# Root on ScalarE, 16-bit scaled weights and three product buffers in a fused adapter and feed-forward kernel

### What does this kernel compute?

```python
def activation_quant(x):
    scale = 127.0 / jnp.clip(jnp.max(jnp.abs(x), axis=-1, keepdims=True), EPS, None)
    return jnp.clip(jnp.round(x * scale), -128.0, 127.0) / scale
def weight_quant(w):
    scale = 1.0 / jnp.clip(jnp.mean(jnp.abs(w)), EPS, None)
    return jnp.clip(jnp.round(w * scale), -1.0, 1.0) / scale
def subln(x, g):
    var = jnp.mean(jnp.square(x), axis=-1, keepdims=True)
    return x * jax.lax.rsqrt(var + LN_EPS) * g

y = x @ W.T + scaling[idx] * ((x @ A[idx].T) @ B[idx].T)        # tile's adapter
gate = bit_linear(y, w_gate)                                    # bit_linear: both sides quantized
up = bit_linear(y, w_up)
activated = subln(up * jnp.square(jax.nn.relu(gate)), subln_weight)
out = x + bit_linear(activated, w_down)
```

### What does the change do?

The root of the sum of squares is taken on ACT, as a Sqrt, instead of on POOL as a power. The scaled weights are written as 16-bit integers into another tile (`ffn_near`) and clipped from there. `prod`, `prod_g` and `z_q` get a third buffer, and `times_norm(t)` waits for z of tile t - 3. Work is dealt out anew: POOL does four of the six weight scalings (none before; ACT one instead of three, DVE one instead of three), five of six clips, one of two `own_rows`, the square of tile 7 and the rounded z of all tiles but the last; ACT no longer rounds z of tiles 12 and 14, does 7 `keep_q1` instead of 10, 12 `round_y` instead of 15, and 13 `keep_q2` and one half instead of 10; DVE does 9 `keep_q1` instead of 6, 4 `round_y` instead of 1, and 2 `keep_q2` and one half instead of 5 and two halves. The order of calls on ACT, DVE, POOL and TensorE is new throughout, some waits move into the helpers, and TensorE's eleven transposes ahead of the first gate become seven.

```diff
-        prod = ring("prod", 2, [P, I + 2])
-        prod_g = ring("prod_g", 2, [P, I])
-        z_q = ring("z_q", 2, [P, I])
+        prod = ring("prod", 3, [P, I + 2])
+        prod_g = ring("prod_g", 3, [P, I])
+        z_q = ring("z_q", 3, [P, I])
...
         def _(pool):
+            def own_rows(e):
+                nc.gpsimd.tensor_scalar(a_par[:, e, :], a_rows, s_par[:, e:e + 1], 1.0, ALU.mult, ALU.mult).then_inc(s_apar, 1)
+            def scale_weights(n, h):
+                nc.gpsimd.tensor_scalar(ffn_near[n][h][:].bitcast(I16), ffn_raw[n][h][:], w_inv[:, n:n + 1], 1.0, ALU.mult,
+                                        ALU.mult).then_inc(s_mul[n][h], 1)
             def clip(n, h):
-                nc.gpsimd.tensor_scalar(dst, ffn_raw[n][h][:].bitcast(I32), 1.0, -1.0, ALU.min, ALU.max).then_inc(s_clip[n][h], 1)
+                nc.gpsimd.tensor_scalar(dst, ffn_near[n][h][:].bitcast(I16), 1.0, -1.0, ALU.min, ALU.max).then_inc(s_clip[n][h], 1)
+            def square_relu(t):
+                pool.wait_ge(s_relu, t + 1)
+                nc.gpsimd.tensor_tensor(at(square, t)[:], at(relu, t)[:], at(relu, t)[:], ALU.mult).then_inc(s_square, 1)
             def times_norm(t):
-                if t >= 2:
-                    pool.wait_ge(s_zq, t - 1)
+                if t >= 3:
+                    pool.wait_ge(s_zq, t - 2)
-            def norm_root(t):
-                if t != LAST:
-                    pool.wait_ge(s_sq, t + 1)
-                nc.gpsimd.tensor_tensor(at(norm, t)[:], at(sum_sq, t)[:], half[:], ALU.pow).then_inc(s_norm, 1)
...
             times_norm(8)
-            round_z(7)
-            norm_root(8)
+            round_z(6)
             pool.wait_ge(s_prod, 10)
             times_norm(9)
+            round_z(7)
...
         def _(act):
             def scale_weights(n, h):
-                nc.scalar.activation(ffn_raw[n][h][:].bitcast(I32), ffn_raw[n][h][:], ACT.Identity,
+                nc.scalar.activation(ffn_near[n][h][:].bitcast(I16), ffn_raw[n][h][:], ACT.Identity,
                                      scale=w_inv[:, n:n + 1]).then_inc(s_mul[n][h], 1)
-            def round_z(t):
-                act.wait_ge(s_zscale, t + 1)
+            def norm_root(t):
+                nc.scalar.activation(at(norm, t)[:], at(sum_sq, t)[:], ACT.Sqrt).then_inc(s_norm, 1)
+            def keep_q2_half(h):
...
-            nc.scalar.activation(table_in[:], half[:], ACT.Identity)
+            nc.scalar.activation(table_in[:], half[:], ACT.Sqrt)
...
+            act.wait_ge(s_sq, 9)
+            norm_root(8)
             square_relu(10)
-            keep_q2(6)
+            relu_gate(11)
+            keep_q2(5)
...
         def _(dve):
             def scale_weights(n, h):
-                nc.vector.tensor_scalar(ffn_raw[n][h][:].bitcast(I32), ffn_raw[n][h][:], w_inv[:, n:n + 1], None,
+                nc.vector.tensor_scalar(ffn_near[n][h][:].bitcast(I16), ffn_raw[n][h][:], w_inv[:, n:n + 1], None,
                                         ALU.mult).then_inc(s_mul[n][h], 1)
+            def clip(n, h):
...
             product(12)
+            finish(6)
+            scale_out(7)
+            keep_q1(14)
...
         def _(pe):
-            stay_warm(gate_ps, 11)
+            stay_warm(gate_ps, 7)
```

More of the change, by code:

```diff
@@ L257, in times_norm_half @@
                                         ALU.mult).then_inc(s_last["prodg"][h], 1)
+            pool.wait_ge(s_second, 16)
+            pool.wait_ge(s_spar, 1)
+            own_rows(0)
+            pool.wait_ge(s_winv, 1)
+            scale_weights(0, 1)
             pool.wait_ge(s_mul[0][1], 1)
@@ L262, in _ @@
             clip(0, 0)
+            pool.wait_ge(s_winv, 2)
+            scale_weights(1, 1)
             pool.wait_ge(s_mul[1][0], 1)
             clip(1, 0)
[L265 to L268, removed]
+            pool.wait_ge(s_winv, 3)
+            scale_weights(2, 0)
+            scale_weights(2, 1)
             pool.wait_ge(s_prod, 1)
@@ L271, in _ @@
             times_norm(0)
-            norm_root(0)
+            pool.wait_ge(s_mul[2][0], 1)
+            clip(2, 0)
             pool.wait_ge(s_prod, 2)
             times_norm(1)
-            norm_root(1)
-            round_z(0)
             pool.wait_ge(s_mul[2][1], 1)
@@ L421, in _ @@
             sum_abs(2, 1)
+            keep_q1(1)
             relu_gate(0)
             square_relu(0)
-            round_y(2)
             relu_gate(1)
@@ L434, in _ @@
             sum_squares(1)
-            scale_weights(2, 1)
+            relu_gate(3)
+            act.wait_ge(s_sq, 2)
+            norm_root(1)
+            square_relu(3)
             round_y(5)
-            relu_gate(3)
-            act.wait_ge(s_prod, 3)
             sum_squares(2)
-            square_relu(3)
+            relu_gate(4)
+            act.wait_ge(s_sq, 3)
+            norm_root(2)
+            square_relu(4)
             round_y(6)
[L442 to L445, removed]
+            relu_gate(5)
             sum_squares(3)
[L447 to L450, removed]
+            square_relu(5)
+            keep_q2(0)
+            relu_gate(6)
+            keep_q1(7)
+            square_relu(6)
+            norm_root(3)
             sum_squares(4)
-            square_relu(5)
             round_y(8)
-            keep_q1(7)
-            relu_gate(6)
+            act.wait_ge(s_sq, 5)
+            norm_root(4)
+            relu_gate(7)
+            sum_squares(5)
             keep_q2(1)
-            square_relu(6)
             round_y(9)
[L459 to L463, removed]
-            keep_q2(2)
-            relu_gate(8)
-            sum_squares(6)
+            sum_squares(6)
+            relu_gate(8)
+            act.wait_ge(s_sq, 6)
+            norm_root(5)
+            keep_q2(2)
+            act.wait_ge(s_prod, 8)
+            sum_squares(7)
+            act.wait_ge(s_sq, 7)
+            norm_root(6)
+            square_relu(8)
+            relu_gate(9)
             keep_q2(3)
[L468 to L471, removed]
             round_y(11)
-            relu_gate(9)
-            keep_q2(5)
             square_relu(9)
+            norm_root(7)
+            keep_q2(4)
+            relu_gate(10)
             act.wait_ge(s_prod, 9)
@@ L488, in _ @@
+            norm_root(9)
             sum_squares(10)
+            keep_q1(13)
+            square_relu(12)
+            round_y(14)
+            relu_gate(13)
+            norm_root(10)
             keep_q2(7)
[L490 to L493, removed]
+            square_relu(13)
             sum_squares(11)
[L495 to L499, removed]
+            keep_q2(8)
@@ L500, in _ @@
+            relu_gate(14)
+            act.wait_ge(s_sq, 12)
+            norm_root(11)
+            square_relu(14)
+            round_y(15)
             sum_squares(12)
-            keep_q2(10)
-            round_y(15)
-            relu_gate(14)
             keep_q1(15)
-            square_relu(14)
-            act.wait_ge(s_prod, 14)
+            act.wait_ge(s_sq, 13)
+            norm_root(12)
+            act.wait_ge(s_col, 14)
             sum_squares(13)
-            round_z(12)
             act.wait_ge(s_last['gate'][0], 1)
@@ L510, in _ @@
             relu_gate_half(0)
-            act.wait_ge(s_prod, 15)
-            sum_squares(14)
+            act.wait_ge(s_sq, 14)
+            norm_root(13)
+            keep_q2(10)
             act.wait_ge(s_last['relu'][0], 1)
             square_relu_half(0)
-            keep_q2(12)
             act.wait_ge(s_last['gate'][1], 1)
             relu_gate_half(1)
+            keep_q2(11)
             act.wait_ge(s_last['relu'][1], 1)
             square_relu_half(1)
-            act.wait_ge(s_last['prod'][0], 1)
+            act.wait_ge(s_col, 15)
@@ L521, in _ @@
+            sum_squares(14)
+            keep_q2(12)
+            act.wait_ge(s_sq, 15)
+            norm_root(14)
             sum_squares_half(0)
-            act.wait_ge(s_zq, 14)
-            round_z(14)
+            keep_q2(13)
             act.wait_ge(s_last['squares'][0], 1)
-            act.wait_ge(s_last['prod'][1], 1)
+            act.wait_ge(s_col, 16)
             sum_squares_half(1)
             keep_q2(14)
+            act.wait_ge(s_ssum, 1)
+            norm_root(15)
             act.wait_ge(s_zscale, 16)
@@ L655, in _ @@
             last.then_inc(s_spar, 1)
+            dve.wait_ge(s_apar, 1)
             dve.wait_ge(s_second, 16)
             dve.wait_ge(s_spar, 1)
-            own_rows(0)
             own_rows(1)
@@ L683, in _ @@
             sum_abs(2, 0)
-            scale_weights(1, 1)
-            dve.wait_ge(s_qturn, 2)
-            keep_q1(1)
+            dve.wait_ge(s_winv, 2)
+            scale_weights(1, 0)
+            dve.wait_ge(s_mul[1][1], 1)
+            clip(1, 1)
+            dve.wait_ge(s_yinv, 2)
+            inverse_cube(1)
             largest_y(2)
-            constants()
-            step_y(2)
-            inverse_step_y(2)
             dve.wait_ge(s_tot, 3)
             mean(2)
```

(273 more changed lines are left out.)

387 lines of the change are left out of this document (156 added, 231 removed).

### What does the profiler show before the change?

The page is one execution under the profiler, slowest core; times in us unless marked ns, Lnnn a source line. Parts: engine busy times, 40 slices in busy tenths (PEclk is TensorE's granted clock), DMA queues, the critical chain, the costliest instruction groups (busy, mean ns, idle before and its releaser), DMA issues.

```text
span 90.2 us, 1763 instructions
## 1 busy us (share of the span) xinstructions
PE 79.0 (88%) x556; PEld 53.6 (59%) x564; DVE 80.0 (89%) x237; ACT 78.3 (87%) x123; POOL 67.8 (75%) x64
## 2 busy tenths in 40 slices
PE   3999787999799999999999999999989987876660
PEld 3977565765265656648587667667756563455430
DVE  1038799999999999999999999999999999999960
ACT  4235999999999999999999999999999999999300
POOL 4100047549999998989999999999999998999000
PEclk9999999999999999999999999999999999999999
DMA  2999999999900000100011011001101101111111
GB/s 36 378 296 401 407 418 365 393 404 354 311 28 4 0 0 7 58 0 0 3 55 56 17 51 58 4 0 62 58 6 59 58 14 45 66 50 58 59 58 58
DMA packets 6138, 10.72 MB, mean 119 GB/s; under 512 B 498, under 2 KB 4594, under 8 KB 6002
## 3 DMA queue, kind: packets, MB, share of 16 engines
q1 hardware_dynamic: 6128, 10.62, 33.0%
q10 hardware_dynamic: 2, 0.00, 0.0%
HBM read 8.52 MB, written 2.10 MB: 118 GB/s over the span
## 4 chain that ended last, share of the span: by engine, by line
POOL 34%; DVE 21%; PE 19%; DMA 8%; issue 8%; ACT 6%; SPq 1%; DVEq 0%; POOLq 0%
POOL prod_g L243 19%; POOL z_q L252 11%; DMA gate_raw<-in_gate_wt 8%; PE y_ps L1020 5%; DVE prod L594 5%; DVE z_max L598 4%; PE gate_ps L1032 4%; PE up_ps L1041 4%; PE o_ps L1065 3%; POOL norm L248 2%; ACT up_near L346 2%; DVE o_sb L626 2%; DVE y_max L538 2%; PE z_ps L1072 2%; DVE prod L630 1%
## 5 line engine op out<-in xcount | busy, mean ns | idle before, releaser
L243 POOL TENSOR_TENSOR prod_g<-prod,g_all 128x1024 f32<-128x1024 f32 x15 | 35.5, 2364 | 0.8 <-ACT z_q L380 0.4
L594 DVE TENSOR_TENSOR prod<-square,up_ps 128x1024 f32<-128x1024 f32 x15 | 18.2, 1210 | 0.0
L598 DVE TENSOR_REDUCE z_max<-prod_g 128x1 f32<-128x1024 f32 x15 | 18.1, 1208 | 0.0
L1065 PE MATMUL o_ps<-down_t,q_t 128*128 128x256 bf16 x120 | 15.6, 273 | 1.2 <-DVE o_sb L626 0.7
L375 ACT ACTIVATE squares<-prod 128x1026 bf16<-128x1026 f32 x15 | 16.6, 1108 | 0.0
L360 ACT ACTIVATE square<-relu 128x1024 f32<-128x1024 f32 x15 | 16.5, 1102 | 0.0
L372 ACT ACTIVATE relu<-gate_ps 128x1024 f32<-128x1024 f32 x15 | 15.8, 1056 | 0.0
L1020 PE MATMUL y_ps<-w_eff,x_t 128*128 x56 | 15.4, 397 | 0.5 <-ACT y_q L368 0.5
L1041 PE MATMUL up_ps<-up_t,q_t 128*128 128x512 bf16 x57 | 14.8, 379 | 0.5 <-DVE prod L594 0.2
L1032 PE MATMUL gate_ps<-gate_t,q_t 128*128 128x512 bf16 x55 | 14.3, 379 | 0.8 <-POOL gate_t L238 0.6
L252 POOL TENSOR_SCALAR z_q<-prod_g,z_scale 128x1024 f32<-128x1024 f32 x13 | 14.5, 1116 | 0.5 <-DVE z_scale L608 0.5
(11 more groups left out here) (104 smaller groups left out, 131.7 us busy)
## 6 DMA issues: line engine op xcount, KB each, us to landing
out<-o_sb SPq DMA_DIRECT2D x16, 128.0 KB, 1.7
x_res<-in_x SPq DMA_DIRECT2D x2, 768.0 KB, 15.9
gate_raw<-in_gate_wt SPq DMA_DIRECT2D x2, 512.0 KB, 6.5
up_raw<-in_up_wt SPq DMA_DIRECT2D x2, 512.0 KB, 8.0
down_raw<-in_down_wt SPq DMA_DIRECT2D x2, 512.0 KB, 9.5
x_t<-in_x_rest SPq DMA_DIRECT2D x1, 1024.0 KB, 14.8
second<-in_second SPq DMA_DIRECT2D x1, 512.0 KB, 3.9
g_all<-in_norm_w SPq DMA_DIRECT2D x1, 512.0 KB, 10.5
```

What stands on the lines that cost most here:

```text
L243: nc.gpsimd.tensor_tensor(at(prod_g, t)[:], at(prod, t)[:, 0:I], g_all[:], ALU.mult).then_inc(s_pg, 1)
L594: nc.vector.tensor_tensor(at(prod, t)[:, 0:I], at(square, t)[:], up_ps[:], ALU.mult).then_inc(s_prod, 1)
L598: nc.vector.tensor_reduce(at(z_max, t)[:], at(prod_g, t)[:], AX.X, ALU.max, apply_absolute_value=True).then_inc(s_zmax, 1)
L1065: last = nc.tensor.matmul(o_ps, at(q2_t, t)[:, b * P:(b + 1) * P], down_t[b // (KI // 2)][:, b % (KI // 2), :], start=(b == 0), stop=(b == ...
```

### What were the times without the change?

| quantity | value |
|---|---|
| time, median of 3 runs | 92.05 us (91.41 to 92.23) |
| profiled execution, its own time | 92.92 us |
| its span in the trace | 90.2 us |
| busy share of the span | PE 88%, DVE 89%, ACT 87%, POOL 75% |
| chain of work that ended last | POOL 34%, DVE 21%, PE 19%, DMA 8%, issue 8%, ACT 6% |
| TensorE granted clock | 0.999 of full |

### Faster or slower?

New time over old: 0.991, so faster.

Over 20 executions each the changed kernel takes 91.37 us at the median, the kernel before 92.14: a ratio of 0.991, 95% interval 0.988 to 0.994. It is faster by 0.8 us, half of the 1.6 us that were forecast.

A forecast was written before the change was run, and what follows sets the result against it. ACT, DVE and TensorE were taken to set the pace at nearly the old value. With about 1.5 us of load to gain and perhaps 0.3 in the tail, it took 1.6 us off 92.05: 90.4 us, between 88.6 and 92.4.

The forecast's parts named there:

- no engine has slack: Mid-run, between 50 and 60 us: TensorE, DVE, ACT and POOL are all busy for 9.95 us or more of 10.
- the 4 us freed in POOL's loop: POOL's stretch, 41 to 72 us: without the root a tile takes 3.44 us instead of 3.95, 4 us over eight tiles.
- ACT's load: Whole run on ACT: gains 7.0 us of roots and `keep_q2`, loses 8.5 us of other work, so 1.5 less.
- a term of it: Sixteen roots added on ACT, put at about 0.2 us each, going by the one-column instruction of 203 ns.
- DVE's load: DVE loses about 4.3 us and gains about 2.8, so 1.5 less, most of it ahead of the first product.
- what can be had is about 1.5 us of load: Whole kernel: ACT, DVE and TensorE set the pace at nearly the old value, leaving about 1.5 us to gain.
- The tail: End of the run, DVE busy 7.09 of 10.2 us: shorter root and shared last copies may give 0.3 us more.
- The way to the other side: Roots on ACT each wait another 0.2 us for their sum: 3.2 us more, about 93.7 us; slower by over 1%, chance 0.15.

### Why the direction was right and the size twice too large

The main cause of the measured outcome: ACT, which waited only 0.14 us in the 66 between its first relu and its last sum of squares, was given 1.4 us less to do there, and got through only 0.7 us sooner and waits 0.86, because DVE, whose work in that stretch fell by only 0.7 us (65.50 to 64.81), was almost as full and now has the least room: it waits 0.14 us in the 62.6 from its first product to 81.7 us. A start that is 0.5 us earlier and a tail that is 0.4 longer make it 0.8 us in all (91.37 against 92.14 us).

- The prediction said that no engine has slack, and that little of the 4 us freed in POOL's loop would be seen, since the other three stand right behind. For POOL that held. With 13 us taken off POOL in the changed kernel the time fell by 0.4 us (90.84 against 91.25), and with the root alone moved in the kernel before, POOL waited and the time rose by 1.3%. The chain of waits that gave POOL 34% had not shown who held the pace.
- It added up ACT's load as 1.5 us less. As a sum that was right (78.3 to 76.9 us in the traces, 1.4), though a term of it was off. DVE's load, also put at 1.5 less, fell by 2.4 (80.0 to 77.6): 1.0 ahead of ACT's first relu, 0.7 in ACT's stretch and 0.7 behind it. A root holds ACT for 0.10 us, not for the 0.2 of its record: the next instruction starts 0.10 us after it. In the trace of the changed kernel (start us, us, instruction):

```profile
73.07 0.20 ACT L386 ACTIVATE norm<-sum_sq 128x1 f32<-128x1 f32 x1
73.17 1.02 ACT L364 ACTIVATE q_t<-z_ps 128x1024 bf16<-128x1024 f16 x1
```

  The Trainium skill, "ScalarE: Activation LUTs", section "What ACT_TABLE_LOAD costs", says that back-to-back ACTIVATEs overlap by about 93 ns; the trace agrees, with 0.10 us of 0.20 hidden. Besides, one of the two weight scalings that left ACT lay ahead of its first relu, and between 10 and 20 us ACT is now busy 9.14 us instead of 9.97: part of that relief is waited away too.
- The step that failed is the next one: "what can be had is about 1.5 us of load", taken off the time whole, as if the load of ACT and DVE fell alike where the pace is set. The prediction itself had most of DVE's relief ahead of the first product, and behind that point DVE became the limit: ACT's 1.4 us became 0.7 us of time. With 13 us less on POOL, 4 on ACT or 5.5 on TensorE the stretch from ACT's first relu to its last sum of squares of the changed kernel stays at 65.3 us, and DVE waits the same 0.14. With 5 us less on DVE it falls, but only to 65.1, as ACT and TensorE are then busy 10.00 of 10 us at 50 to 60; lightening ACT and DVE together gives 64.8, and ACT, DVE and POOL 64.4. Load taken off one or two of four nearly full engines was worth only the gap to the next, here some tenths of a microsecond. Whether full engines alone or also the fixed orders make that gap so small was not shown.
- The tail was to give 0.3 us through a shorter root and shared copies. From ACT's last sum of squares to the end it takes 6.1 us instead of 5.7. The root isn't what lengthened it, though it starts later: in ACT's order it stands behind the copy of tile 14 (81.80 to 82.82) and starts 0.95 us after its sum, on POOL 0.1 us after. It ends at 82.92, and the step that needs it starts only at 83.13, behind an output of DVE; with the root alone moved in the kernel before, it stands behind that copy too, and the tail takes 5.7 us. The shared copies cost some of it: ACT copies its half of the last q2 in 0.60 us, where DVE took 0.42, and the chain of waits ends through that copy. The remainder no run took apart.
- The way to the other side, a root that costs ACT another 0.2 us of waiting, didn't come: no ACT wait for a sum of squares shows in the trace. But the root without the new deal is slower all the same, by 1.3%.

The Trainium skill, "Perfetto Trace Analysis", section "Identifying the Most-Contended Engine", has the engine with the highest occupancy optimized first, and TensorE's headroom judged by its MFU (the share of its peak rate) and its LDWEIGHTS share instead of its matmul share. TensorE aside, that engine is here DVE, busy 87% against ACT's 86%. The traces agree on the engine, as DVE waits least; but being the fullest of four makes its relief worth little: with 5 us less on DVE the time from ACT's first relu to the end fell by 0.6 us, with 4 less on ACT by 0.1. With ACT, DVE and POOL lightened, TensorE held the chain from 40 to 62 us, with LDWEIGHTS busy 6.95 of 10 us at 50 to 60; by that share it would have had room. There the measurement decides.

### What carries over to other kernels?

When every engine is busy 9.5 of 10 us, don't add up what the change frees: look for the engine that never waits between its first and last work (here ACT, 0.14 us in 66), then for the next one (here DVE, 0.33 us in 64), and expect of a relief no more than what comes off both in the same stretch (here 0.7 us). An early milestone is no measure either: the product of tile 14 came 4.2 us earlier (74.5 to 70.3), the end 0.8. And a part that moves work onto the fullest engine is paid for by the rest of the change: it should be priced together with what leaves that engine.

### What did the runs show of the hardware?

TensorE's clock fell where TensorE got less to do. In one execution of the changed kernel TensorE is busy 1.12 us of the two at 10 to 12 us, where it is 1.66 in the trace above, and the granted clock is then 0.50, the 1.2 GHz level, from 12 to 15 us (us, PE, PEld, DVE, ACT, POOL, clock, DMA):

```profile
10.00:12.00 2.00, 1.12 (x7) 0.98 (x8) 1.90 (x6) 2.00 (x4) 1.03 (x1) 0.97 1.04 420
12.00:15.00 3.00, 3.00 (x13) 2.46 (x12) 1.58 (x6) 1.76 (x4) 2.16 (x3) 0.50 0.83 320
```

The first product comes 1.1 us later for it. With half of `down` left out TensorE had 5.5 us less to do, and eleven of twelve executions ran at a mean clock of 0.94 to 0.98 and were 1.3 to 3.1 us slower than the one at full clock. The Trainium skill, "TensorE: Matmul & The Clock Gate", section "What's actually happening", has a gate that passes only part of the clock's pulses unless TensorE has been busy; the trace agrees, with 0.50 behind the stretch in which it was busy 56% of the time.

One table load serves the square root and every other function here: one ACT_TABLE_LOAD of 1283 ns before the change and after it.

ACT's records grow while it runs without a break. In the kernel before, the square of a 128x1024 tile is recorded with 1.06 us at the start and 1.19 at 72 us, while the read of the accumulator follows the sum of squares after 0.95 us at both ends. Means of records therefore overstate what an engine is held.
